# Chunks of the value products in an attention and expert kernel: one chunk behind every third transposed score tile

## The diff under test

The value products are no longer two halves of the slot before. A list is made up ahead: behind every third transposed fill TensorE multiplies 384 columns (512 where at least 1,024 wait), running on across the border of a slot, so that a chunk can be 128 columns of one slot and 256 of the next. A piece that crosses the border is two sets of matmuls in a row. What waits is multiplied in full before the experts and after the last fill. The probabilities get four places instead of two, in all of the `work` buffer. The copy of the collected output moves behind a given exponential of a later slot, and its transposition from a slot's place 0 to place 2 of the next eight. In the last 14 slots the order of the heads is chosen by slot.

```diff
-PART = HALF // 2
+ROW = 3
+ROW_COLS = ROW * HALF // GH
+P_BUFFERS = 4
...
-        probs = work[:, GH * L:].rearrange("p (s h q) -> p s h q", s=2, h=GH)
+        probs = work[:].rearrange("p (s h q) -> p s h q", s=P_BUFFERS, h=GH)
...
-        T_ORDER = (0, 2, 1, 3)
+        def t_order(slot):
+            if slot + LEAD <= ALL_SLOTS:
+                return 0, 2, 1, 3
+            _, _, qh, j = at_slot(slot)
+            return (1, 0, 3, 2) if j % 2 == qh else (0, 1, 2, 3)
...
-            return slot // KT - 1 if slot > 0 and slot % KT == 0 else None
+            return slot // KT - 1 if slot > KT and slot % KT == 2 else None
...
+        def give_values(t, whole, cols):
+            nonlocal given
+            chunks = value_chunks[t] = []
+            while cols > 0:
+                slot, first = divmod(given, HALF)
+                if chunks and not whole and slot % KT == 0 and first == 0:
+                    break
+                n = min(cols, HALF - first)
+                chunks.append((slot, first, first + n))
+                given, cols = given + n, cols - n
+                if first + n == HALF and slot % KT == KT - 1:
+                    copy_after[max(t - 1, t_at["scores", slot, GH - 1])] = slot // KT
+        for slot in range(-1, ALL_SLOTS - 1):
+            for n in range(GH):
+                row = (row + 1) % ROW
+                if row == 0:
+                    t = t_at["scores", slot + 1, n]
+                    waiting = HALF * sum(t_at["scores", s, GH - 1] <= t - T_BANKS for s in range(slot + 1)) - given
+                    give_values(t, False, HALF if waiting >= 2 * HALF else min(waiting, ROW_COLS))
+            if slot == MOE_AFTER:
+                give_values(t_at["scores", slot + 1, GH - 1], True, HALF * (slot + 1) - given)
+                row = 0
+        give_values(t_at["scores", ALL_SLOTS - 1, GH - 1], True, HALF * ALL_SLOTS - given)
...
-                    nc.scalar.activation(probs[:, slot % 2, h], ps[:, t % T_BANKS, :], ACT.Exp).then_inc(exp_done, 1)
+                    nc.scalar.activation(probs_of(slot)[:, h], ps[:, t % T_BANKS, :], ACT.Exp).then_inc(exp_done, 1)
+                    if t in copy_after:
+                        output_copy(copy_after[t])
...
-                if slot >= 0 and slot % KT == KT - 1:
-                    output_copy(slot // KT, slot)
...
+            dve.wait_ge(p_free, MOE_AFTER + 1 + P_BUFFERS)
...
-                    i = mm(ps[32 * h:32 * h + 32, O_BANK, cols], vg[:, hg, at:at + 32], probs[:, slot % 2, h, cols],
-                           start=j == 0 and part == 0, stop=j == KT - 1 and part == 1, skip_group_check=True)
-                if part == 1:
+                    i = mm(ps[32 * h:32 * h + 32, O_BANK, first:last], vg[:, hg, at:at + 32], probs_of(slot)[:, h, first:last],
+                           start=j == 0 and first == 0, stop=j == KT - 1 and last == HALF, skip_group_check=True)
+                if last == HALF:
...
-                        if n == 1 and slot >= 0:
-                            weigh_values(slot, 0)
+                        for chunk in value_chunks.get(t, ()):
+                            weigh_values(*chunk)
...
-                if slot >= 0:
-                    if not filled:
-                        weigh_values(slot, 0)
-                    weigh_values(slot, 1)
```

More of the change, by code:

```diff
@@ L376, in gated_attention_moe, with probs_of @@
         t_at, u_at = t_fills.at, u_fills.at
+        def probs_of(slot):
+            return probs[:, (slot + 2) % P_BUFFERS]
+        value_chunks, copy_after = {}, {}
+        given, row = 0, 0
+        def give_values(t, whole, cols):
[21 more added lines that the diff above has]
+        give_values(t_at["scores", ALL_SLOTS - 1, GH - 1], True, HALF * ALL_SLOTS - given)
         def pair(u):
@@ L484, in attention @@
                     if not (last and hg > 0):
-                        sp.wait_ge(p_free, group * SLOTS + 2)
+                        sp.wait_ge(p_free, group * SLOTS + P_BUFFERS)
                         load_features(b + (hg + 3) // HG, (hg + 3) % HG)
@@ L656, in exps @@
                 act.wait_ge(p_free, slot + 1)
-                for n, h in enumerate(T_ORDER):
+                for n, h in enumerate(t_order(slot)):
                     t = t_at["scores", slot, n]
                     act.wait_ge(st_ps, t + 1)
-                    nc.scalar.activation(probs[:, slot % 2, h], ps[:, t % T_BANKS, :], ACT.Exp).then_inc(exp_done, 1)
+                    nc.scalar.activation(probs_of(slot)[:, h], ps[:, t % T_BANKS, :], ACT.Exp).then_inc(exp_done, 1)
+                    if t in copy_after:
+                        output_copy(copy_after[t])
             def take_maxima(r):
@@ L668, in take_maxima, with output_copy @@
                 nc.scalar.activation(max_rows[:, r % 2], ps[0:MAXIMA, t % T_BANKS, 0:P], ACT.Identity).then_inc(exp_done, 1)
-            def output_copy(n, slot):
-                act.wait_ge(p_free, slot + 3)
+            def output_copy(n):
+                act.wait_ge(p_free, KT * (n + 1) + P_BUFFERS)
                 nc.scalar.activation(o_sb[:, n % 2 * HALF:(n % 2 + 1) * HALF], ps[:, O_BANK, :],
@@ L1035, in _ @@
             mm, turn = nc.tensor.matmul, nc.tensor.transpose
-            pe.sem_inc(p_free, 2)
+            pe.sem_inc(p_free, P_BUFFERS)
             pe.sem_inc(slot_turned, 4)
@@ L1163, in rank, with weigh_values @@
                    start=True, stop=True).then_inc(s_ps, 1)
-            def weigh_values(slot, part):
+            def weigh_values(slot, first, last):
                 b, hg, qh, j = at_slot(slot)
[L1168 to L1173, removed]
+                if first == 0:
+                    if j == 0:
+                        if qh == 0:
+                            pe.wait_ge(values_in[hg], 16 * (b + 1))
+                        pe.wait_ge(o_free, slot // KT + 1)
                     pe.wait_ge(exp_done, exps_of(slot))
@@ L1212, in attention_slot @@
                 if filled and units:
-                    for n, h in enumerate(T_ORDER):
+                    for n, h in enumerate(t_order(slot + 1)):
                         t, kt = t_at["scores", slot + 1, n], key_tile(j, h)
@@ L1219, in attention_slot @@
                         scores_own(*unit, n % 2, u)
-                        if n == 1 and slot >= 0:
-                            weigh_values(slot, 0)
+                        for chunk in value_chunks.get(t, ()):
+                            weigh_values(*chunk)
                 elif filled:
+                    order = t_order(slot + 1)
                     for n in (0, 2):
-                        fills = [(key_tile(j, T_ORDER[i]), T_ORDER[i], qh, t_at["scores", slot + 1, i]) for i in (n, n + 1)]
+                        fills = [(key_tile(j, order[i]), order[i], qh, t_at["scores", slot + 1, i]) for i in (n, n + 1)]
                         for fill in fills:
@@ L1228, in attention_slot @@
                             scores_t_own(hg, *fill)
-                        if n == 0 and slot >= 0:
-                            weigh_values(slot, 0)
+                        for *_, t in fills:
+                            for chunk in value_chunks.get(t, ()):
+                                weigh_values(*chunk)
                 elif units:
```

## The computation

```python
# x: (4, 1024, 128), 16 heads of 8, 8 experts of 512 hidden, top 2
xn = layernorm(x)
q, k, v = split(xn @ Wqkv + bqkv)                       # 16 heads
scores = einsum("bqhd,bkhd->bhqk", q, k) / sqrt(8) - slope[h] * |q_pos - k_pos|
s = einsum("bhqk,bkhd->bqhd", softmax(scores), v) @ Wout + bout
g = silu(moe(xn))          # norm, gate, 2 of 8 experts per token, gelu, residual
out = x + s * g
```

## Baseline

| what | value |
|---|---|
| median of the timed executions | 968.5 us |
| the profiled execution, its own time | 970.14 us |
| its span | 968.3 us |
| TensorE matmul, busy | 900.4 us (93%) |
| VectorE, busy | 806.1 us (83%) |
| ScalarE, busy | 703.5 us (73%) |
| chain that ended last, TensorE's share | 70% |
| chain, line 1177 alone | 24% |

### Profiler output for the unedited kernel

How to read it: one execution, slowest core, us unless ns; L and a number is a source line. 1 busy time by engine, 2 the same in 40 slices (tenths; PEclk the granted TensorE clock), 3 DMA queues, 4 the chain that set the end, 5 groups by cost and what they waited for, 6 DMA issues and landing times.

```text
span 968.3 us, 28671 instructions
## 1 busy us (share of the span) xinstructions
PE 900.4 (93%) x11418; PEld 524.1 (54%) x11419; DVE 806.1 (83%) x1225; ACT 703.5 (73%) x1468; POOL 240.0 (25%) x258
## 2 busy tenths in 40 slices
PE   3879599999899999999999999989999999999996
PEld 2663244454444445454444444479999954454453
DVE  7989499999799999999999999954444479999774
ACT  6740288787688888888888888865555588887874
POOL 4760000000377600000000000012222247778400
PEclk9785599999999999999999999999999999999999
DMA  9699750303542430303113030312222123111051
GB/s 195 207 296 326 174 124 4 62 4 85 198 115 63 103 58 8 62 5 63 35 32 62 3 63 4 72 42 66 65 65 65 60 59 77 37 47 40 11 133 44
DMA packets 56369, 78.26 MB, mean 81 GB/s; under 512 B 9857, under 2 KB 34982, under 8 KB 56150
## 3 DMA queue, kind: packets, MB, share of 16 engines
q1 hardware_dynamic: 47608, 54.74, 24.5%
q0 software_dynamic: 8304, 21.64, 6.8%
q10 hardware_dynamic: 346, 0.28, 0.1%
HBM read 44.12 MB, written 32.51 MB: 79 GB/s over the span
## 4 chain that ended last, share of the span: by engine, by line
PE 70%; DVE 17%; DMA 5%; ACT 3%; SPq 2%; issue 2%; POOL 0%; DVEq 0%; ACTq 0%
PE ps L1177 24%; PE ps L1129 16%; PE ps L1107 9%; DVE row_max L904 8%; PE ps L1265 7%; PE ps L1274 7%; PE ps L1092 4%; DVE xn L746 2%; ACT work L660 2%; DMA max_dram<-max_rows 2%; PE ps L1153 2%; DVE stats L732 1%; DMA qf<-max_dram 1%; DMA k_dram<-attn 1%; SPq L451 1%
## 5 line engine op out<-in xcount | busy, mean ns | idle before, releaser
L660 ACT ACTIVATE work<-ps 128x512 f32<-128x512 f32 x1024 | 555.7, 597 | 138.1 <-PE ps L1092 87.9
L904 DVE TENSOR_REDUCE row_max<-ps 128x1 f32<-128x1024 f32 x512 | 614.0, 1221 | 47.8 <-PE ps L1092 34.7
L1129 PE MATMUL ps<-qf,kf 63*128 63x512 bf16 (+4 forms) x1536 | 337.5, 310 | 16.8 <-DMA qf<-max_dram 15.8
L1107 PE MATMUL ps<-kf,qf 60*128 60x512 bf16 (+4 forms) x1536 | 343.7, 320 | 5.9 <-DVE row_max L904 5.2
L1177 PE MATMUL ps<-work,vg 128*32 128x256 f32 x4096 | 328.6, 393 | 5.7 <-issue 3.6
L1129 PEld LDWEIGHTS ps<-qf,kf 63*128 63x128 bf16 x1536 | 92.8, 94 | 220.7 <-ACT work L660 170.5
L1092 PE MATMUL ps<-ahead_sb,diag 64*128 64x64 f16 x2560 | 193.6, 191 | 0.0
L1092 PEld LDWEIGHTS ps<-ahead_sb,diag 64*128 64x128 f16 x2560 | 160.1, 96 | 46.9 <-issue 3.6
L578 POOL DMA_DIRECT2D slot_y<-slot_out x71 | 38.3, 540 | 408.8 <-DVE slot_out L1013 408.6
L1107 PEld LDWEIGHTS ps<-kf,qf 60*128 60x128 bf16 x1536 | 106.3, 95 | 42.2 <-DVE row_max L904 20.4
L705 ACT ACTIVATE work<-ps,bias_cols 128x128 f32<-128x128 f32 x284 | 81.1, 368 | 63.9 <-PE ps L1265 63.8
(11 more groups left out here) (148 smaller groups left out, 528.4 us busy)
## 6 DMA issues: line engine op xcount, KB each, us to landing
qf<-q_dram SPq DMA_DIRECT2D x64, 192.0 KB, 5.4
kf<-k_dram SPq DMA_DIRECT2D x32, 192.0 KB, 6.2
slot_x<-picked POOLq DMA_DIRECT2D x1, 4608.0 KB, 14.9
slot_in<-slot_x SPq DMA_DIRECT2D x71, 64.0 KB, 1.8
slot_y<-slot_out POOLq DMA_DIRECT2D x71, 64.0 KB, 1.8
xn<-in_L_attn_x SPq DMA_DIRECT2D x8, 512.0 KB, 6.2
vg<-v_dram SPq DMA_DIRECT2D x16, 236.0 KB, 6.8
v_dram<-work POOLq DMA_DIRECT2D x3, 944.0 KB, 8.6
```

The lines of the kernel that those rows point to most:

```text
L660: nc.scalar.activation(probs[:, slot % 2, h], ps[:, t % T_BANKS, :], ACT.Exp).then_inc(exp_done, 1)
L904: reduce(row_max[:, r % 2, h, qt % QT:qt % QT + 1], ps[:, pair(u):pair(u) + 2, :].rearrange("p b q -> p (b q)"), AX.X, ALU.max).then_inc(s ...
L1107: i = mm(bank[:, a - first:z - first], q[:, BEFORE if past else AFTER, :], kf[rows, hg, h // 2, a:z], start=n == 0, stop=n == len(parts_of ...
L1129: i = mm(bank[:, a - first:z - first], keys, qf[rows, hg, h // 2, AFTER if past else BEFORE, a:z], start=n == 0, stop=n == len(parts_of) - ...
```

## Measured

New time over old: 1.0608, so slower.

The changed kernel takes 1028.83 us (median of 4 executions, 1024.85 to 1030.65) against 968.33 us before: a ratio of 1.0608, 95% interval 1.0588 to 1.0628. It is 60.5 us slower. The profiled execution took 1024.85 us; its span is 1023.0 us.

What follows compares the result with a forecast made beforehand. The prediction took TensorE to bound the kernel where the change acts, with VectorE close behind. From 968.5 us it took 16 us for the stretches with maxima and 2 for the last 14 slots: about 950.5 us, range 942 to 961.

Steps and rivals of the forecast that it cites:

- TensorE is freed of about 41 us of crossings, less 8 for reloads: Score-to-value crossings on TensorE: about 170 of 512 go, at 0.24 us each 41 us, with about 8 us taken off.
- the 8 us for reloads: Pieces of values that cross a slot: reloading inside them takes about 8 us off TensorE's gain.
- VectorE comes next and caps the gain: Stretches with row maxima: VectorE's unchanged maxima come next, idle 26 us and 4.5 us, so not all gain reaches the end.
- of the remaining 26 or so I expect about 60%, 16 us: VectorE's idle time in the stretches with maxima, without the start-up wait: about 60% of some 26 us, 16 us, saved.
- start-up wait: Part of VectorE's idle time in the stretches with maxima: one wait of 4.3 us, left out of what can be saved.
- Uneven chunks make the two engines wait for one another: Chunks at uneven distances, only two pairs of banks: VectorE and TensorE wait mutually, so only about 60%, 16 us, is gained.
- its way to a slower result: Longer chunks hold up VectorE's fills: 0.1 us idling per 128 chunk pairs at slot borders, about 981 us; chance of slower 0.08.
- The last 14 slots give 2 us by fewer crossings and a new order of heads: The last 14 slots, without maxima: perhaps 2 us saved by fewer crossings and the new order of heads.

## Looking back

### Why the prediction was wrong

The prediction was 950.5 us, 942 to 961, and faster; measured were 1028.83 us, 60.5 us slower than before. It treated VectorE's idle time as a store of which the change could save a part; what failed is that step, since the change made more of this idle time.

**The main cause.** The scores whose row maxima VectorE takes are computed in units of two halves into one pair of PSUM banks, of which there are two; VectorE reduces a unit in 1.22 us and frees the pair. Before the change every group of value matmuls stood behind a whole unit. Counting by threes puts every second chunk, mostly 384 columns and 0.79 us long, between the two halves of a unit. A freed pair then needs about 1.7 us to be full, VectorE has only one reduce of work meanwhile, and since TensorE works in order, it too stands still waiting for a pair before it may go on to that chunk. Three units took 4.05 us in the stretch looked at, where their reduces took 3.49. Three comparisons show it: with groups of 256 columns, as long as before, kept between units the kernel took 968.7 us, and with the same groups shifted by one fill into the units 1029.4 us; moving the chunks ahead of the unit they split took the kernel from 1028.8 to 996.1 us; and with a reduce of 0.69 us the change was 6.9 us faster than the same kernel without it (949.8 and 956.7 us).

**TensorE is freed of about 41 us of crossings, less 8 for reloads: right in size, as far as the records show.** The kernel's list has 341 groups instead of 512, 171 fewer. The busy time of the value matmuls fell by 36 us, from 328.6 to 292.6; their records overlap the next scores a little and do not contain the 0.1 us of entering, so this is no direct measure of the sum. Little of it reached the end even with VectorE out of the way: with the short reduce the change gained 6.9 us, and TensorE waited 21.4 us for exponentials instead. The Trainium skill, "TensorEngine Tiling (Array Packing)", Key Properties, states that changing the tiling mode drains TensorE. The trace agrees with a fixed price at each change: a group costs about 0.14 us beside its columns, whatever its length, from 128 to 512 columns. A chunk that crosses a slot border (16 matmuls) takes the same 0.79 us as one of 8, so the 8 us for reloads was too much.

**VectorE comes next and caps the gain: right, but read only as a sum.** This is the step that failed: "of the remaining 26 or so I expect about 60%, 16 us". It took VectorE's idle time, some 26 us over the two attention stretches, as a store from which a share can be won, because VectorE's total load did not grow. It did not (523.97 and 522.34 us busy in the long stretch), and yet its idle time before the reduces grew from 47.8 to 105.1 us. With two pairs the question is not how busy an engine is in the mean but how long one pair is from freed to full, against one reduce. From the rows read beforehand this could be had: a chunk of 0.57 us and half as many columns more, 0.43 / 2, is 0.78 us; with the two unit halves around it, 0.38 us each, that is 1.54 us against a reduce of 1.22 us. The prediction did not look at which chunks fall inside a unit. (The wait of 4.3 us that it set aside as a start-up wait lies in the middle, at 251 us, behind a DMA of query features; this changes little.)

**Uneven chunks make the two engines wait for one another: right in kind, too small.** That uneven chunks with only two pairs of banks make the engines wait stood in the prediction as a discount on the gain, and its way to a slower result was that long chunks hold up VectorE's fills, at 0.1 us for each of 128 pairs of chunks around a slot border, 981 us. The place was not the border of a slot but the inside of a unit, 161 times. Spread over these, the 57 us of new idle time are 0.36 us each; in the stretch looked at it was about 0.5 us for every three units.

**The last 14 slots give 2 us by fewer crossings and a new order of heads: not seen.** The end, from the last unit matmul, took 55.3 us before and 55.4 after.

**What was left out altogether: the length of a chunk.** Even between units length costs: 512 columns once a slot took 1002.1 us against 968.7 with 256 twice, and there TensorE waited 42.1 us for ScalarE's exponentials, 121 times; the transposed scores, which ScalarE empties, have only three banks. That these waits are the cost of length is read from the trace, not isolated by a run. In the change itself this is the lesser part: with exponentials of 0.38 instead of 0.60 us it still took 1021.0 us. Of the 28 us that stay when the chunks are moved ahead of the units, some go with a shorter reduce, which brings that kernel to 964.2 us, 32 us less, while it brings the kernel before to 956.7 us, 12 us less; that order also costs 14 us by itself once the reduce is short, probably since a fill of transposed scores then begins without a unit half beside it, which no run isolates. What 384 columns cost in a kernel where no chunk splits a unit and no fill stands alone was not measured.

The four places for probabilities, the later output copy and the lag of the values play no part: with all of them, and 256 columns between units, the kernel took 968.7 us.

### What to carry to other kernels

When long work is put into an in-order engine that feeds another through a ring of two buffers, compute the time from a buffer freed to the buffer full, with that work in it, and compare it with the consumer's time for one buffer; put the work at the borders of the consumer's units. Here 0.57 us of it, moved from the border into the unit, cost 60.7 us of 969. Fewer and longer pieces save the fixed cost (0.14 us of leaving here), but they can starve another consumer: 512 columns in a row, 1.0 us, cost 33 us against 256 twice. When two engines are busy for 98% and 95% of a stage, as here, time saved on one was worth little, and the order of the work cost far more than it.

### What the runs showed of the hardware that was not expected

Value groups from start to next start took 0.36, 0.57, 0.79 and 1.00 us for 128, 256, 384 and 512 columns: 0.21 us per 128 columns and about 0.14 us fixed. For the shortest, a group began at 323.68 and the next score at 324.04, in the kernel with the chunks moved ahead of the unit.

TensorE's busy share says little here. Two kernels with the same matmuls, 256 columns between units and inside them, show on the page of the profile

```profile
PE 899.2 (93%) x11410; PEld 521.5 (54%) x11411; DVE 808.2 (84%) x1225; ACT 705.9 (73%) x1468; POOL 240.0 (25%) x258
```
```profile
PE 952.0 (93%) x11410; PEld 542.3 (53%) x11411; DVE 819.1 (80%) x1225; ACT 706.8 (69%) x1468; POOL 239.7 (23%) x258
```

the first at 968.7, the second at 1029.4 us. Both are 93% busy, so 53 us of the 61 us lost count as busy. The unit matmuls alone show most of it, at the same mean length:

```profile
L1149 PE MATMUL ps<-kf,qf 60*128 60x512 bf16 (+4 forms) x1536 | 348.7, 321 | 7.6 <-DVE row_max L945 6.7
L1149 PE MATMUL ps<-kf,qf 60*128 60x512 bf16 (+4 forms) x1536 | 390.8, 322 | 16.5 <-DVE row_max L945 15.4
```

Equal matmuls with a longer busy time overlap less. The Trainium skill, "Trainium Kernel Development and Optimization", Best Practices, says to judge the distance to the roofline by MFU (the arithmetic done as a share of the peak) and by the busy share of the weight loads, not by that of the matmuls. This pair agrees on the matmuls. The weight loads, in the time in which at least one was under way, tell the two little better apart: 521.5 and 542.3 us, 54 and 53%.

Reading every second element of PSUM, the reduce over 512 values took 0.69 us against 1.22 for 1,024 in a row, and value matmuls that read each column twice ran as long as plain ones (409 and 407 ns).
